# Where the mean of |w| of a binarized FFN weight is computed in an 8-core attention and FFN kernel

## The chip, the cores and the metric

One Trainium2 chip, 8 cores, each with its own share of the work and no exchange between them. The metric is the device time in microseconds of the slowest core. The number shown is the median of three runs of the kernel before.

## The reference

The input is x (1 x 8192 x 2048). A layernorm gives xn. One branch is causal attention in a sliding window of 1024 with 16 heads of 128 and tanh soft-capping at 30, then Wo. The other is a linear layer whose weight is binarized: each row of the weight is replaced by its signs times the mean of its absolute values, and SiLU follows. The output is x + attention * SiLU(FFN).

```python
def binarize_weight(w):
    alpha = jnp.mean(jnp.abs(w), axis=1, keepdims=True)      # one number per output feature
    bw = jnp.where(w >= 0, 1.0, -1.0) * alpha
    return bw
xn = _layernorm(x, axis=-1)
s = _L0_attn_ref(xn, Wq, Wk, Wv, Wo)
g = _silu(jnp.einsum('bsi,oi->bso', xn, binarize_weight(weight)) + bias)
x = x + s * g
```

## The kernel before

Each core computes 1024 rows of the output and needs the 1024 rows before them for keys and values, so it works on a slab of 2048 rows. Every engine has its order of work written out by hand; semaphores join them.

**Start.** Sixteen blocks of x are loaded, normalized (VectorE, ScalarE, GpSimd), transposed on TensorE and stored as `xn_fm` in bf16. The first pair of heads is projected in between.

**Head pairs.** `g` counts pairs of heads, 0 to 7. In the stage of pair g, TensorE computes 20 projection tiles `T = 20 g + t` (t = 0 to 7 keys, 8 to 15 values, 16 to 19 queries, 16 or 32 matmuls each) and after each tile one step of the attention of pair g - 1: `scores` in steps 0 to 17 and `values` after steps 6, 10, 15 and 19. VectorE, in the same order, evicts each tile from one of two PSUM banks (`bank_free` holds TensorE until the tile before last has been evicted), then does `masks` (steps 5, 9, 14, 18) or `norm` (6, 10, 15, 19). ScalarE does tanh and exp of the scores. SP issues a DMA transpose of each normalized result (L155). GpSimd's queue loads the weights into a ring of five slots, cast from float32 to bf16 on the way; each load waits for the tile that frees its slot.

**FFN.** Four output blocks `ob` of 512 features, each with 8 tiles of 128 rows (L384 to L400). The attention of the last pair runs in the first 20 of the steps. The weight lies transposed, inputs over partitions. `absacc` (L508) sums |w| over the 16 input chunks of each partition into `acc`, 8 VectorE instructions per block. TensorE then multiplies `acc` by a matrix full of 1/2048 (L389, float32), which sums over partitions and leaves alpha, one number per column, in all 128 rows. VectorE copies it to `alpha_b`, and multiplies each tile by it (L603); GpSimd adds the bias, ScalarE takes tanh, VectorE finishes the gate (L583). `signs` (L520) replaces w by +-0.5 in place. The reductions of block 0 stand in the last pair, those of block ob + 1 after each tile of block ob, and both sign instructions of block ob + 1 behind the last tile of block ob.

**Output.** 32 tiles of the Wo product (L410), each multiplied by its gate (L620) and added to a 128 x 512 piece of x, `xr`, loaded by SP (L168).

Of the kernel before, what the change touches and what calls it, by code (L numbers as in the profile page):

```python
# [7 lines left out]
F32 = mybir.dt.float32  # L8
# [3 lines left out]
ALU = mybir.AluOpType  # L12
# [18 lines left out]
    "pv_mm", "rc_done", "norm_done", "o_tr", "abs_acc", "sgn_done", "bias_half", "u_done",  # L31
    "th_done", "z_done", "out_done", "x_log",
)
SEM_RINGS = {"x_ld": NXB, "w_ld": NW, "bias_ld": 4, "xr_ld": 4, "y_st": 4}


def build_nc():
# [7 lines left out]
    wo = nc.dram_tensor("wo", [4, 128, 16, 512], F32, kind="ExternalInput").ap()  # L45
    biasb = nc.dram_tensor("biasb", [128, D], F32, kind="ExternalInput").ap()
# [21 lines left out]
    acc = nc.alloc_sbuf_tensor("acc", [128, 2, 512], F32)  # L68
# [3 lines left out]
    def at(t):  # L72
        return nc.lookup_mloc(t).addr
# [6 lines left out]
    bias_sb = nc.alloc_sbuf_tensor_at("bias_sb", [128, 3, 512], F32, offset=at(k_fm[0]))  # L80
    ubuf = nc.alloc_sbuf_tensor_at("ubuf", [128, 2, 512], F32, offset=at(v_aug[0]))
# [62 lines left out]
    def prog_sync(e):  # L144
# [4 lines left out]
        e.dma_start(out=bias0[:], in_=biasb[:, 0:512]).then_inc(R["bias_ld"][0], 16)  # L149
        for U in range(32):  # L150
            e.wait_ge(S["norm_done"], U + 1)
            if U >= 1:
                e.wait_ge(S["o_tr"], 16 * U)
            g, h, qB = U // 4, (U // 2) % 2, U % 2
            e.dma_start(out=o_fm[:, 2 * g + h, qB * 512:qB * 512 + 512].rearrange("p (j q) -> p j q", q=128),  # L155
                        in_=o_nm[:, U % 2].rearrange("p j d -> p (j d)"),
                        transpose=True).then_inc(S["o_tr"], 16)
            if U == 27:

                for ob in range(1, 4):  # L160
                    e.dma_start(out=bias_sb[:, ob - 1], in_=biasb[:, ob * 512:ob * 512 + 512]).then_inc(
                        R["bias_ld"][ob], 16)
# [96 lines left out]
    def prog_tensor(e):  # L259
# [124 lines left out]
        for ob in range(4):  # L384
            T = T_ffn(ob, 0)
            bank_free(T)
            e.wait_ge(S["abs_acc"], 8 * (ob + 1))
            for i in range(2):
                m = e.matmul(pr_ps[:, T % 2], meanm[:], acc[:, i], start=(i == 0), stop=(i == 1))  # L389
# [98 lines left out]
    def prog_vector(e):  # L488
# [19 lines left out]
        def absacc(ob, k):  # L508

            half, c0 = k // 4, 128 * (k % 4)  # L510
            if k % 4 == 0:
                n = w_f(ob, half)
                e.wait_ge(R["w_ld"][n % NW], w_val(n))
            if k == 0 and ob >= 1:
                e.wait_ge(S["proj_mm"], T_ffn(ob - 1, 0) + 1)
            w = w_half(w_f(ob, half))[:, :, c0:c0 + 128].rearrange("p a b -> p b a")
            e.tensor_reduce(acc[:, half, c0:c0 + 128], w, axis=AX.X, op=ALU.add,  # L517
                            apply_absolute_value=True).then_inc(S["abs_acc"], 1)

        def signs(ob, half):  # L520
            e.wait_ge(S["abs_acc"], 8 * ob + 4 * half + 4)
            w = w_tile(w_f(ob, half))
# [35 lines left out]
        for g in range(1, NG):  # L558
            p = g % 2
            for t in range(20):  # L560
# [13 lines left out]
                attention(g - 1, t)  # L574
                if g == 7:
                    if t < 8:
                        absacc(0, t)
                    elif t < 10:
                        signs(0, t - 8)
# [6 lines left out]
        for ob in range(4):  # L586
# [7 lines left out]
            attention(7, 9 * ob)  # L594
            for tc in range(8):
# [11 lines left out]
                if ob < 3:  # L607
                    absacc(ob + 1, tc)
            if ob < 3:
                signs(ob + 1, 0)  # L610
                signs(ob + 1, 1)
# [28 lines left out]
def _prep_in_maps(L0_attn_x, L0_attn_Wq, L0_attn_Wk, L0_attn_Wv, L0_attn_Wo,  # L640
# [12 lines left out]
    wf_b = blk(L0_ffn_weight, 512)  # L653
    biasb = np.ascontiguousarray(np.broadcast_to(
# [7 lines left out]
    for c in range(8):  # L662
# [3 lines left out]
        else:  # L666
# [6 lines left out]
            "biasb": biasb, "vcol": vc, "trih": tri, "identh": ident, "meanh": meanm,  # L673
# [10 lines left out]
```

## Time and profile before

| what | value |
|---|---|
| median of three runs | 1000.18 us (999.07 to 1000.35) |
| profiled execution, device time | 1002.25 us |
| its span, slowest core (core 7) | 1000.7 us |
| its span, fastest core (core 1) | 989.1 us |
| TensorE, VectorE, ScalarE, GpSimd busy | 94%, 36%, 36%, 11% of the span |
| mean granted TensorE clock, core 7 | 0.991 |
| one pair of heads | 85.4 us |
| FFN, from the first mean matmul to the first Wo matmul | 725.8 to 871.9 us |

The profile is of one execution and one core. "Busy" is time in which an instruction runs; the waits give, for an engine and a line, how long the engine stood before that line and which engine's result ended the wait. The granted clock is 1.00 at 2.4 GHz and lower where part of the time was spent at 1.2 GHz.

### The profile page before, as it was taken

How to read it: one execution, taken by the hardware profiler on the slowest of the kernel's cores; microseconds unless marked ns; L12 is line 12 of the kernel's file. 1: busy time of each engine (PE TensorE's matmuls, PEld its weight loads, DVE VectorE, ACT ScalarE, POOL GpSimd, SP SyncE). 2: the span in 40 equal slices, each digit the busy share in tenths (PEclk: the TensorE clock that was granted, in tenths of full speed). 3: DMA queues.
4: the chain of work that ended last, by engine and by line, in shares of the span. 5: the costliest groups of instructions: out<-in, count | busy, mean ns of one | idle time of the engine just before them, and what ended most of it. 6: DMA issues, size and time to landing. Idle time of an engine off the chain costs nothing.

```text
span 1000.7 us, 16197 instructions; the slowest of 8 cores (989.1 to 1000.7 us)
## 1 busy us (share of the span) xinstructions
PE 939.5 (94%) x6416; PEld 573.0 (57%) x6416; DVE 364.8 (36%) x732; ACT 361.9 (36%) x406; POOL 111.2 (11%) x112
## 2 busy tenths in 40 slices
PE   0499999999999999999999999999998988989998
PEld 0376547855864875685586578558644543434343
DVE  1772012222232222222222222363268887332433
ACT  0466254434434443442544344344365621100000
POOL 0545000000000000000000000000033334400000
PEclk9999999999999999999999999999999999999899
DMA  8796542140222322204122220402244163298763
GB/s 257 162 298 142 90 80 48 23 79 11 44 49 48 54 48 49 41 13 77 20 54 48 48 48 12 90 6 48 49 80 64 37 122 52 33 175 171 179 201 127
DMA packets 35915, 81.96 MB, mean 82 GB/s; under 512 B 19712, under 2 KB 19968, under 8 KB 28672
## 3 DMA queue, kind: packets, MB, share of 16 engines
q0 software_dynamic: 5760, 41.95, 25.4%
q1 hardware_dynamic: 29504, 38.81, 13.5%
q8 instruction: 52, 0.85, 0.3%
q10 hardware_dynamic: 576, 0.17, 0.1%
q14 instruction: 23, 0.19, 0.1%
HBM read 110.27 MB, written 8.39 MB: 119 GB/s over the span
## 4 chain that ended last, share of the span: by engine, by line
PE 88%; DMA 7%; DVE 3%; issue 1%; POOL 0%; ACT 0%; ACTq 0%; DVEq 0%; SPq 0%; POOLq 0%
PE pr_ps L291 23%; PE pr_ps L281 22%; PE pr_ps L300 11%; PE pr_ps L397 10%; PE pr_ps L410 8%; PE o_ps L335 6%; PE s_ps L320 5%; DMA xr<-xs 3%; DMA vcol_sb<-vcol 2%; DMA wring<-wv 2%; PE s_ps L273 1%; PE s_ps L323 1%; DVE acc L517 1%; PE pr_ps L389 1%; DVE xn_fm L583 0%
## 5 line engine op out<-in xcount | busy, mean ns | idle before, releaser
L438 ACT ACTIVATE s_ps<-s_ps 128x1024 f32<-128x1024 f32 x144 | 145.2, 1008 | 343.3 <-PE s_ps L320 203.1
L291 PE MATMUL pr_ps<-wring,xn_fm 128*128 128x256 bf16 x2048 | 235.3, 274 | 5.3 <-DMA wring<-wv 5.3
L281 PE MATMUL pr_ps<-xn_fm,wring 128*128 128x512 bf16 x1024 | 231.3, 379 | 0.0
L291 PEld LDWEIGHTS pr_ps<-wring,xn_fm 128*128 128x128 bf16 x2048 | 200.2, 98 | 35.7 <-issue 5.5
L281 PEld LDWEIGHTS pr_ps<-xn_fm,wring 128*128 128x128 bf16 x1024 | 99.0, 98 | 111.5
L444 ACT ACTIVATE ebuf<-s_ps 128x1024 bf16<-128x1024 f32 x144 | 147.5, 1024 | 21.2 <-ACT s_ps L438 0.9
L410 PE MATMUL pr_ps<-wring,o_fm 128*128 128x512 bf16 x512 | 116.6, 392 | 8.1 <-DVE om L620 8.1
L397 PE MATMUL pr_ps<-wring,xn_fm 128*128 128x512 bf16 x512 | 114.2, 380 | 0.6 <-DVE wring L523 0.4
L300 PE MATMUL pr_ps<-xn_fm,wring 128*128 128x512 bf16 x512 | 114.1, 379 | 0.0
L565 DVE CAST k_fm<-pr_ps 128x512 bf16<-128x512 f32 x56 | 38.7, 692 | 178.5 <-PE pr_ps L281 178.5
L568 DVE CAST v_aug<-pr_ps 128x512 bf16<-128x512 f32 x56 | 38.7, 692 | 156.9 <-PE pr_ps L291 156.9
L410 PEld LDWEIGHTS pr_ps<-wring,o_fm 128*128 128x128 bf16 x512 | 51.2, 100 | 73.3 <-issue 16.5
L397 PEld LDWEIGHTS pr_ps<-wring,xn_fm 128*128 128x128 bf16 x512 | 49.9, 98 | 61.1 <-issue 3.6
L300 PEld LDWEIGHTS pr_ps<-xn_fm,wring 128*128 128x128 bf16 x512 | 49.8, 98 | 58.7
L320 PE MATMUL s_ps<-q_fm,k_fm 128*128 128x512 bf16 (+3 forms) x288 | 80.7, 344 | 0.0
L335 PEld LDWEIGHTS o_ps<-v_aug,ebuf 128*128 128x128 bf16 x1152 | 68.1, 97 | 6.6 <-issue 0.2
L335 PE MATMUL o_ps<-v_aug,ebuf 128*128 128x129 bf16 x1152 | 70.6, 219 | 0.0
L517 DVE TENSOR_REDUCE acc<-wring 128x128 f32<-128x1024 bf16 x32 | 61.3, 1914 | 0.0
L273 PE MATMUL s_ps<-ident,xn_tm 128*128 128x128 bf16 x256 | 20.1, 241 | 33.8 <-POOL xn_tm L190 30.3
L496 DVE BATCH_NORM_STATS2 stats<-xbuf 128x6 f32<-128x512 f32 x64 | 39.6, 681 | 20.3 <-DMA xbuf<-xs 20.2
L572 DVE CAST q_fm<-pr_ps 128x512 bf16<-128x512 f32 x28 | 19.4, 692 | 73.8 <-PE pr_ps L300 73.8
L234 POOL TENSOR_TENSOR ubuf<-ubuf,bias_sb 128x512 f32<-128x512 f32 x24 | 36.1, 1503 | 68.2 <-DVE ubuf L603 68.2
(43 smaller groups left out, 420.1 us busy)
## 6 DMA issues: line engine op xcount, KB each, us to landing
xbuf<-xs SPq DMA_DIRECT2D x16, 1024.0 KB, 15.2
wring<-wv POOLq DMA_DIRECT2D x8, 1024.0 KB, 9.9
wring<-wk POOLq DMA_DIRECT2D x8, 1024.0 KB, 9.9
wring<-wq POOLq DMA_DIRECT2D x8, 1024.0 KB, 9.8
wring<-wf POOLq DMA_DIRECT2D x8, 1024.0 KB, 10.2
wring<-wo POOLq DMA_DIRECT2D x8, 1024.0 KB, 14.7
xr<-xs SPq DMA_DIRECT2D x32, 256.0 KB, 5.8
y<-out_st SPq DMA_DIRECT2D x32, 256.0 KB, 3.4
```

The source lines that it names most:

```text
L281: m = e.matmul(pr_ps[:, T % 2], w[:, dk, oc * 128:oc * 128 + 128], xn_fm[:, dk, nb * 512:nb * 512 + 512], start=(dk == 0), stop=(dk == 15))
L291: m = e.matmul(pr_ps[:, T % 2, c * 256:c * 256 + 256], xn_fm[:, dk, rows:rows + 128], w[:, dk], start=(dk == 0), stop=(dk == 15))
L300: m = e.matmul(pr_ps[:, T % 2], w[:, dk, oc * 128:oc * 128 + 128], xn_fm[:, dk, 1024 + nb * 512:1024 + nb * 512 + 512], start=(dk == 0), s ...
L320: m = e.matmul(bank[:, 0:cut], k_fm[p][:, h, (kc + s) * 128:(kc + s + 1) * 128], q_fm[p][:, h, q0:q0 + cut], start=True, stop=True)
L335: m = e.matmul(o_ps[:, j, 0:129], ebuf[:, 9 * qB + slot_of(c), j * 128:j * 128 + 128], v_aug[p][:, 4 * qB + c, h, 0:129], start=(c == j), ...
L397: m = e.matmul(pr_ps[:, T % 2], xn_fm[:, dk, 1024 + tc * 128:1024 + tc * 128 + 128], w_half(w_f(ob, dk // 8))[:, dk % 8], start=(dk == 0), ...
L410: m = e.matmul(pr_ps[:, T % 2], o_fm[:, dk, tc * 128:tc * 128 + 128], w_half(w_o(ob, dk // 8))[:, dk % 8], start=(dk == 0), stop=(dk == 15))
L438: e.activation(s_ps[:, b:b + 2], s_ps[:, b:b + 2], AF.Tanh, scale=float(SCALE / CAP)).then_inc(S["tanh_done"], 1)
L444: e.activation(ebuf[:, 2 * k:2 * k + 2], s_ps[:, b:b + 2], AF.Exp, scale=float(CAP)).then_inc(S["exp_done"], 1)
L496: m = e.bn_stats(stats[:, t % 2, 6 * c:6 * c + 6], xbuf[t % NXB][:, 512 * c:512 * c + 512])
L517: e.tensor_reduce(acc[:, half, c0:c0 + 128], w, axis=AX.X, op=ALU.add, apply_absolute_value=True).then_inc(S["abs_acc"], 1)
L565: m = e.tensor_copy(k_fm[p][:, oc, nb * 512:nb * 512 + 512], pr_ps[:, T % 2])
```

## The change

alpha is no longer taken from the transposed bf16 weight. A second copy of the weight, `wfr`, in its natural order (a row is an output feature) and in float32, is loaded in 32 pieces of 128 rows x 1024 columns into one buffer `nat`. SP issues these loads between its transposes, five per pair; each waits for the reduction of the piece before. VectorE reduces a piece with one instruction (`abs_rows`) after tiles 3, 6, 9, 13 and 18 of the pairs 1 to 7, until the 32 are done (in pair 7 at tile 6). So each partition holds the sum of one row. Both halves are added (tile 9 of pair 7). To bring the sums along the free axis and into all partitions, VectorE multiplies the identity by each column of sums (`diagonals`, four 128 x 128 blocks for an output block), and TensorE multiplies these blocks by the matrix of 1/2048, 128 columns each. The diagonals of block 0 stand at tile 19 of pair 7, those of block ob + 1 at the head of block ob. The signs of block 0 move to tiles 10 and 11 of pair 7, those of block ob + 1 to tiles 3 and 6 of block ob.

```diff
@@ -65,7 +66,8 @@
     vcol_sb = nc.alloc_sbuf_tensor("vcol_sb", [128, 16, 1], BF16)
     stats = nc.alloc_sbuf_tensor("stats", [128, 2, 24], F32)
     mv = nc.alloc_sbuf_tensor("mv", [128, 16, 6], F32)
-    acc = nc.alloc_sbuf_tensor("acc", [128, 2, 512], F32)
+    nat = nc.alloc_sbuf_tensor("nat", [128, 1024], F32)
+    asum = nc.alloc_sbuf_tensor("asum", [128, 2, 16], F32)
     alpha_b = nc.alloc_sbuf_tensor("alpha_b", [128, 512], F32)
     bias0 = nc.alloc_sbuf_tensor("bias0", [128, 512], F32)
@@ -78,6 +80,7 @@
     xn_tm = nc.alloc_sbuf_tensor_at("xn_tm", [128, NXT, D], BF16, offset=at(ebuf))
     bias_sb = nc.alloc_sbuf_tensor_at("bias_sb", [128, 3, 512], F32, offset=at(k_fm[0]))
+    diag = nc.alloc_sbuf_tensor_at("diag", [128, 4, 128], F32, offset=at(k_fm[0]) + 6144)
     ubuf = nc.alloc_sbuf_tensor_at("ubuf", [128, 2, 512], F32, offset=at(v_aug[0]))
     tbuf = nc.alloc_sbuf_tensor_at("tbuf", [128, 2, 512], F32, offset=at(v_aug[0]) + 4096)
     xr = nc.alloc_sbuf_tensor_at("xr", [128, 4, 512], F32, offset=at(k_fm[1]))
@@ -147,7 +150,21 @@
                 e.wait_ge(S["xn_done"], t - NXB + 1)
             e.dma_start(out=xbuf[t % NXB][:], in_=xs[t * 128:(t + 1) * 128, :]).then_inc(R["x_ld"][t % NXB], 16)
         e.dma_start(out=bias0[:], in_=biasb[:, 0:512]).then_inc(R["bias_ld"][0], 16)
+        def nat_load(k):
+
+            if k >= 1:
+                e.wait_ge(S["abs_row"], k)
+            e.dma_start(out=nat[:], in_=wfr[(k // 2) * 128:(k // 2) * 128 + 128,
+                                           (k % 2) * 1024:(k % 2) * 1024 + 1024]).then_inc(R["nat_ld"][0], 16)
+
         for U in range(32):
+            if U < 28:
+
+                k = 5 * (U // 4) + (0 if U % 4 == 0 else U % 4 + 1)
+                if k < 32:
+                    nat_load(k)
+                if U % 4 == 0 and k + 1 < 32:
+                    nat_load(k + 1)
             e.wait_ge(S["norm_done"], U + 1)
             if U >= 1:
                 e.wait_ge(S["o_tr"], 16 * U)
@@ -384,9 +401,9 @@
         for ob in range(4):
             T = T_ffn(ob, 0)
             bank_free(T)
-            e.wait_ge(S["abs_acc"], 8 * (ob + 1))
-            for i in range(2):
-                m = e.matmul(pr_ps[:, T % 2], meanm[:], acc[:, i], start=(i == 0), stop=(i == 1))
+            e.wait_ge(S["diag_set"], ob + 1)
+            for j in range(4):
+                m = e.matmul(pr_ps[:, T % 2, j * 128:j * 128 + 128], meanm[:], diag[:, j], start=True, stop=True)
             m.then_inc(S["proj_mm"], 1)
             attention(7, 9 * ob)
             e.wait_ge(S["sgn_done"], 2 * (ob + 1))
@@ -505,21 +522,21 @@
             m = e.tensor_copy(v_aug[1][:, :, h, 128:129], vcol_sb[:])
         m.then_inc(S["ones_set"], 1)
-        def absacc(ob, k):
-
-            half, c0 = k // 4, 128 * (k % 4)
-            if k % 4 == 0:
-                n = w_f(ob, half)
-                e.wait_ge(R["w_ld"][n % NW], w_val(n))
-            if k == 0 and ob >= 1:
-                e.wait_ge(S["proj_mm"], T_ffn(ob - 1, 0) + 1)
-            w = w_half(w_f(ob, half))[:, :, c0:c0 + 128].rearrange("p a b -> p b a")
-            e.tensor_reduce(acc[:, half, c0:c0 + 128], w, axis=AX.X, op=ALU.add,
-                            apply_absolute_value=True).then_inc(S["abs_acc"], 1)
+        def abs_rows(k):
+
+            e.wait_ge(R["nat_ld"][0], 16 * (k + 1))
+            e.tensor_reduce(asum[:, k % 2, k // 2:k // 2 + 1], nat[:], axis=AX.X, op=ALU.add,
+                            apply_absolute_value=True).then_inc(S["abs_row"], 1)
+
+        def diagonals(ob):
+            for j in range(4):
+                m = e.tensor_scalar(diag[:, j], ident[:], asum[:, 0, 4 * ob + j:4 * ob + j + 1], None, ALU.mult)
+            m.then_inc(S["diag_set"], 1)
         def signs(ob, half):
-            e.wait_ge(S["abs_acc"], 8 * ob + 4 * half + 4)
-            w = w_tile(w_f(ob, half))
+            n = w_f(ob, half)
+            e.wait_ge(R["w_ld"][n % NW], w_val(n))
+            w = w_tile(n)
             e.tensor_scalar(w, w, 0.0, 0.5, ALU.is_ge, ALU.subtract).then_inc(S["sgn_done"], 1)
         def masks(g, u):
@@ -572,11 +589,21 @@
                     m = e.tensor_copy(q_fm[p][:, oc, qb * 512:qb * 512 + 512], pr_ps[:, T % 2])
                 m.then_inc(S["ev_dve"], 1)
                 attention(g - 1, t)
+                if t in (3, 6, 9, 13, 18):
+                    k = 5 * (g - 1) + (3, 6, 9, 13, 18).index(t)
+                    if k < 32:
+                        abs_rows(k)
                 if g == 7:
-                    if t < 8:
-                        absacc(0, t)
-                    elif t < 10:
-                        signs(0, t - 8)
+                    if t == 9:
+                        e.wait_ge(S["abs_row"], 32)
+                        e.tensor_tensor(asum[:, 0], asum[:, 0], asum[:, 1], ALU.add).then_inc(S["abs_sum"], 1)
+                    elif t in (10, 11):
+                        signs(0, t - 10)
+                    elif t == 19:
+                        e.wait_ge(S["abs_sum"], 1)
+
+                        e.wait_ge(S["s_mm"], 18 * 7)
+                        diagonals(0)
         def gate(n):
             e.wait_ge(S["th_done"], n + 1)
@@ -592,6 +619,8 @@
             if ob >= 1:
                 gate(8 * ob - 1)
             attention(7, 9 * ob)
+            if ob < 3:
+                diagonals(ob + 1)
             for tc in range(8):
                 n = 8 * ob + tc
                 T = T_ffn(ob, 1 + tc)
@@ -604,11 +633,8 @@
                 attention(7, 9 * ob + 1 + tc)
                 if tc >= 1:
                     gate(n - 1)
-                if ob < 3:
-                    absacc(ob + 1, tc)
-            if ob < 3:
-                signs(ob + 1, 0)
-                signs(ob + 1, 1)
+                if ob < 3 and tc in (3, 6):
+                    signs(ob + 1, tc // 6)
         gate(31)
         for n in range(32):
             ob, tc = n // 8, n % 8
```

## Rows read from the trace of the kernel before

**Rows 1.** The page, part 1: busy time, share of the span, instructions
```profile
PE 939.5 (94%) x6416; PEld 573.0 (57%) x6416; DVE 364.8 (36%) x732; ACT 361.9 (36%) x406; POOL 111.2 (11%) x112
```

**Rows 2.** What TensorE waited for, core 7: total, times, longest
```profile
PE pr_ps L389 <- DVE acc L517: 9.4, 3, 3.4
...
PE pr_ps L410 <- DVE om L620: 8.1, 2, 4.2
```

**Rows 3.** Timeline of TensorE where FFN blocks start: start, duration, what
```profile
725.77 1.93 PE L389 MATMUL pr_ps<-acc,meanm 128*128 128x512 f32 x4
727.54 0.22 PE L320 MATMUL s_ps<-q_fm,k_fm 128*128 128x128 bf16 x1
...
727.98 3.62 PE L397 MATMUL pr_ps<-wring,xn_fm 128*128 128x512 bf16 x16
...
764.27 1.96 PE L389 MATMUL pr_ps<-acc,meanm 128*128 128x512 f32 x4 [3.00 <-DVE acc L517]
...
766.81 3.61 PE L397 MATMUL pr_ps<-wring,xn_fm 128*128 128x512 bf16 x16
...
805.15 1.96 PE L389 MATMUL pr_ps<-acc,meanm 128*128 128x512 f32 x4 [3.00 <-DVE acc L517]
807.53 3.61 PE L397 MATMUL pr_ps<-wring,xn_fm 128*128 128x512 bf16 x16 [0.43 <-DVE wring L523]
...
840.79 3.13 PE L389 MATMUL pr_ps<-acc,meanm 128*128 128x512 f32 x4 [3.42 <-DVE acc L517]
843.72 28.35 PE L397 MATMUL pr_ps<-wring,xn_fm 128*128 128x512 bf16 x128
```

**Rows 4.** Window of one pair: us; PE, PEld, DVE, ACT, POOL busy; clock; DMA
```profile
213.70:299.10 85.40, 85.40 (x642) 56.35 (x640) 21.66 (x60) 36.58 (x36) 1.58 (x3) 1.00 0.25 44
```

**Rows 5.** Groups by line, core 7: shapes, count, busy, mean ns, idle before
```profile
L335 PE MATMUL o_ps<-v_aug,ebuf 128*128 128x129 bf16 x1152 | 70.6, 219 | 0.0
L335 PEld LDWEIGHTS o_ps<-v_aug,ebuf 128*128 128x128 bf16 x1152 | 68.1, 97 | 6.6 <-issue 0.2
L517 DVE TENSOR_REDUCE acc<-wring 128x128 f32<-128x1024 bf16 x32 | 61.3, 1914 | 0.0
...
L496 DVE BATCH_NORM_STATS2 stats<-xbuf 128x6 f32<-128x512 f32 x64 | 39.6, 681 | 20.3 <-DMA xbuf<-xs 20.2
...
L533 DVE TENSOR_TENSOR ebuf<-ebuf,tri 128x128 bf16<-128x128 bf16 x128 | 23.0, 242 | 0.0
...
L389 PEld LDWEIGHTS pr_ps<-acc,meanm 128*128 128x128 f32 x16 | 2.9, 199 | 13.0 <-issue 13.0
```

**Rows 6.** The same view at the start of block 3
```profile
839.00:845.00 6.00, 4.21 (x8) 1.47 (x9) 4.83 (x5) 0.63 (x1) 2.90 (x3) 0.72 0.53 83
```

**Rows 7.** Timeline, VectorE and weight loads where blocks 0, 1 and 3 start
```profile
726.33 0.69 DVE L548 TENSOR_TENSOR o_nm<-o_ps,rcol 128x512 bf16<-128x512 f32 x1
...
764.24 0.30 PEld L389 LDWEIGHTS pr_ps<-acc,meanm 128*128 128x128 f32 x2 [3.46 <-issue]
...
838.75 1.89 DVE L517 TENSOR_REDUCE acc<-wring 128x128 f32<-128x1024 bf16 x1
```

**Rows 8.** The chain that ended last, one piece of a pair
```profile
250.81 3.49 PE pr_ps L291 x32
```

**Rows 9.** Timeline of GpSimd, the second weight load of a pair
```profile
280.45 0.53 POOL L181 DMA_DIRECT2D wring<-wk  x1 [32.93 <-PE pr_ps L291]
```

**Rows 10.** The weight loads (L181), core 7
```profile
DMA to landing us min/median/max: 9.0/10.1/19.6
```

**Rows 11.** The loads of xr, core 7
```profile
DMA to landing us min/median/max: 2.7/5.8/17.3
```

**Rows 12.** Timeline of TensorE on core 5, start of block 1
```profile
764.39 3.75 PE L389 MATMUL pr_ps<-acc,meanm 128*128 128x512 f32 x4 [3.00 <-DVE acc L517]
...
768.79 2.53 PE L397 MATMUL pr_ps<-wring,xn_fm 128*128 128x512 bf16 x7
```

**Rows 13.** What TensorE waited for, core 1
```profile
PE pr_ps L410 <- DVE om L620: 2.8, 2, 2.3
```

More of the change, by code:

```diff
@@ L30 @@
     "ones_set", "proj_mm", "ev_act", "ev_dve", "s_mm", "tanh_done", "exp_done", "mask_done",
-    "pv_mm", "rc_done", "norm_done", "o_tr", "abs_acc", "sgn_done", "bias_half", "u_done",
+    "pv_mm", "rc_done", "norm_done", "o_tr", "abs_row", "abs_sum", "diag_set", "sgn_done", "bias_half", "u_done",
     "th_done", "z_done", "out_done", "x_log",
 )
-SEM_RINGS = {"x_ld": NXB, "w_ld": NW, "bias_ld": 4, "xr_ld": 4, "y_st": 4}
+SEM_RINGS = {"x_ld": NXB, "w_ld": NW, "bias_ld": 4, "nat_ld": 1, "xr_ld": 4, "y_st": 4}
 def build_nc():
@@ L45, in build_nc @@
     wo = nc.dram_tensor("wo", [4, 128, 16, 512], F32, kind="ExternalInput").ap()
+    wfr = nc.dram_tensor("wfr", [D, D], F32, kind="ExternalInput").ap()
     biasb = nc.dram_tensor("biasb", [128, D], F32, kind="ExternalInput").ap()
@@ L653, in _prep_in_maps @@
     wf_b = blk(L0_ffn_weight, 512)
+    wfr = np.ascontiguousarray(np.asarray(L0_ffn_weight, dtype=np.float32))
     biasb = np.ascontiguousarray(np.broadcast_to(
@@ L672, in _prep_in_maps @@
             "xs": xsc, "wq": wq_b, "wk": wk_b, "wv": wv_b, "wf": wf_b, "wo": wo_b,
-            "biasb": biasb, "vcol": vc, "trih": tri, "identh": ident, "meanh": meanm,
+    "wfr": wfr, "biasb": biasb, "vcol": vc, "trih": tri, "identh": ident, "meanh": meanm,
         })
```

## The prediction

> **What bounds the kernel now.** I read the page first: the span is 1000.7 us on the slowest core and 989.1 on the fastest, and TensorE is busy 94% of it, VectorE 36% [rows 1]. So only what TensorE stands idle for, or what it does less of, can move the time. Then the list of what TensorE waited for: two entries touch the FFN and what follows. It waited 9.4 us in 3 waits, the longest 3.4, for the last sum of |w| of the next output block (L517), and 8.1 us in 2 waits in the output stage, behind loads of xr (L620) [rows 2]. The timeline of TensorE at the four starts of an FFN block comes third [rows 3]: the reader is to see that block 0 starts its mean matmuls at once (725.77), and that blocks 1 to 3 start them after 3.00, 3.00 and 3.42 us of idleness. That is VectorE's queue at a block's end: the product with alpha, the gate, the eighth reduction of 1.9 us, and only then does TensorE have its operand. Last come the head pairs. One pair takes 85.40 us, VectorE is busy 21.66 us of it, ScalarE 36.58, the DMA engines a share of 0.25, and TensorE was never idle [rows 4]. A profile of one execution: the device time of it was 1002.25 us, its span 1000.7 us, so some 1.5 us lie around the span; the median of the runs shown, 1000.18 us, is 2.1 us below. I work the sum against the profiled execution and take the same difference off the median.
>
> **Part 1, the reductions leave the FFN.** Removed are 32 reductions of 1914 ns, 61.3 us of VectorE [rows 5]. Of these the 8 of block 0 lay in the last pair beside matmuls, and cost nothing. Of the other 24, 21 lie inside a block, where VectorE was ready before the next tile; the last of each block is what TensorE waits for. With them gone, the operand of a block's mean matmuls is written a whole block earlier (four diagonals, after the attention step at the head of the previous block), so the three waits go: 3.00 + 3.00 + 3.42 = **9.4 us** [rows 3]. Next late after the wait would be the bank: the mean needs the bank of the tile before last, which is evicted one tile earlier, so nothing is late. The two sign instructions of a block (1.22 us each) are moved from the block's end to tiles 3 and 6 of it. At those tiles VectorE then has a product (0.69), a gate (0.71) and a sign, 2.6 us in a tile of 3.45 us or more, and no masks fall on these two tiles: hidden. At a block's end they had a cost, since the first tile of weights had to wait. From the start of the mean to the first weight matmul block 1 takes 764.27 to 766.81 = 2.54 us, block 0 takes 725.77 to 727.98 = 2.21: 0.33 lost. In block 2 no scores stand between: 805.15 to 807.53 = 2.38 against 727.54 - 725.77 = 1.77: 0.61 lost. Together **0.9 us** [rows 3].
>
> Block 3 shows a further loss. Its four mean records take 840.79 to 843.72 = 2.93 us for the same work as the 1.77 of block 0, and the 128 weight matmuls behind them 28.35 us, where 16 of block 0 take 3.62, 0.17 of it the tail of the last one, so 8 x 3.45 + 0.17 = 27.8 for 128. The window 839 to 845 has a granted clock of 0.72, after 3.42 us in which the engine did nothing: part of it at 1.2 instead of 2.4 GHz [rows 3, 6]. Without the wait I expect full clock: 1.16 + 0.5 = **1.7 us**.
>
> **Part 2, the mean matmuls.** Before: 2 matmuls of 512 columns in float32, recorded as 4, 1.77 us. After: 4 matmuls of 128 columns, so 8 records, each with its own weight load. The columns are half. At full overlap a record takes a quarter of the 0.43 us of a long one (1.77 / 4 = 0.44), so 8 x 0.11 = 0.9 us. The two loads that start at 764.24 take 0.30 us together while one takes 0.20, so a load can follow a load after some 0.11 us [rows 5, 7]. At the other end nothing overlaps: 8 x (0.20 + 0.11) = 2.5 us. The nearest row of short matmuls with a load each is the values': 1152 of 129 columns in 70.6 us, 61 ns each although their loads are shown with 97 ns [rows 5], so loads do overlap there; I take 1.1 us. Gain 4 x (1.8 - 1.1) = **2.8 us**, between 3.6 and -2.8.
>
> The Trainium skill, "TensorE: Matmul & The Clock Gate", section "Weight-path perf modes — Fast Weight Load (FWL) and DoubleRow", says that the fast weight load is off for FP32. The trace agrees in so far as a float32 load has 199 ns in the mean and a bf16 load 97 [rows 5]. By that rule doubling the number of loads is the expensive part of this edit, and its result is the second rival below.
>
> **Part 3, a new wait in block 0.** The first diagonals are made at tile 19 of the last pair, behind the last normalization of the attention step, and TensorE has only the 36 value matmuls there, on which that normalization itself waits. Before, the mean started at 725.77, at the end of the values; VectorE's normalization ended at 726.33 + 0.69 = 727.02. Four tensor_scalars of 128 x 128 come behind it. Four masks of that shape take 0.62 us in one go (mean 242 ns each and overlapping, so 0.24 and three steps of 0.13); I take 0.65 (up to 4 x 0.24 = 0.97), and 0.15 from the end of a VectorE result to the matmul (before block 3, 838.75 + 1.89 to 840.79) [rows 3, 5, 7]. The mean then starts at 727.02 + 0.65 + 0.15 = 727.82 us, **2.1 us later** (to 2.4). Queued behind it on TensorE is the attention step, whose scores ScalarE gets 2 us later; it is busy 43% of a pair [rows 4], so it catches up. The diagonals of blocks 1 to 3 stand behind the alpha copy, a gate and, in blocks 1 and 2, masks: the queue ends 0.5 us after the first weight tile does, which delays one product by that much and TensorE not at all, since the bank is wanted a tile later. The same places get a clock question: can 2 us of idleness cost the clock? It would cost 1 to 2 us (part 1); I take none, as three waits of about 3 us on this core show none at two of them.
>
> **Part 4, what is added to the pairs.** 32 loads of 128 x 1024 float32 (512 KB, 16.8 MB in all) on SP's queue, 5 in a pair, and 32 reductions on VectorE. Cost of a reduction: the old one has as many elements per partition, with a stride, at 1914 ns; two statistics instructions of 512 float32 take 2 x 681 = 1.36 us [rows 5], part of it their fixed cost twice. It lies between 1.1 and 1.9; I take 1.2. 5 x 1.2 = 6 us of VectorE per pair, in 64 us that it is idle [rows 4].
>
> There is one buffer, so load k + 1 is issued after reduction k, and SP stands in its queue meanwhile. That wait sits ahead of SP's wait for the next normalization; the reduction comes first in VectorE's order each time, so no transpose is held. The time that matters is from the issue to the reduction that wants it. Tile 9 of a pair starts at 250.81, so tile 7, two of 3.9 us before, at 243.0, behind values 0; their norm and the reduction of tile 6 end at about 245.5, when the third load is issued. Its reduction stands at tile 9, which ends at 254.3, with eviction and masks to 256.2: 10.7 us [rows 8]. The fifth is issued at tile 15 behind a transpose, about 284.8, and wanted at about 295.6: 10.8 us. The other three have 10 us and more with no weight load beside them, or some 13. A 1 MB weight load takes 10.1 us, a 256 KB xr 5.8, each as median, so I put 512 KB between them, 4 to 8 us, and up to 11 with a weight load in front (the one issued at 280.45 ends at about 290.6; then 4.5 more make 295.1) [rows 9 to 11]. Even late rows have more cover: a bank is wanted two tiles after its own. For the third load TensorE stands only if the reduction starts too late for an eviction ahead of tile 12, which starts at 250.81 + 3 x 3.93 + 2.05 of values = 264.65; less 0.69 and 1.9 that is 262.1, which is 16.6 us after the issue; for the fifth after 302.6 (the first scores of the next pair, one tile behind 213.70 + 85.40 = 299.10, want all evictions) - 2.6 = 300.0, 15.2 us. So I count **nothing** for the pairs. The price with that cover gone is in the first rival.
>
> **Sum.** 9.4 + 0.9 + 1.7 + 2.8 - 2.1 = 12.7 us less. 1002.25 - 12.7 = 989.6 for an execution like the profiled one; from the median 1000.18 it is **987.5 us**. Its own range, with the bounds of the mean matmuls left to the rivals and 1 us for clocks: 984.5 to 990.5.
>
> **The rivals.**
> 1. *Rows arrive late, slower than before.* The worst landings in the trace are 17.3 us for an xr of 256 KB and 19.6 us for a weight load [rows 10, 11], where two weight loads had been issued together. If the third and the fifth load of a pair landed at 19.6, TensorE would stand 19.6 - 16.6 = 3.0 and 19.6 - 15.2 = 4.4 us, over six pairs some 44 us: 1000.2 - 12.7 + 44 = 1032. It decides from 12.7 / 12, about 1 us beyond the cover for each of these loads. For it: one buffer, the same DMA engines, eight cores reading the same rows. Against it: the share of DMA in a pair is 0.25, and in the pairs never two weight loads at once. 5%.
> 2. *The short mean matmuls don't overlap their loads.* 2.5 us for a block in place of 1.1, so 4 x 1.4 = 5.6 us given back: 993.1. For it: 199 ns per load. Against it: the two loads within 0.30 us. 15%.
> 3. *More clock comes back.* On core 5, span 999.1, block 1's mean to first weight matmul took 764.39 to 768.79 = 4.40 us against 2.54 on core 7 [rows 3, 12]. If the slowest core is one that lost its clock at all three waits, the gain has 2 x 1.9 more: 983.8. 15%.
> 4. *The output stage gives some back.* Its 8.1 us of waits are 2.8 on core 1, the fastest [rows 2, 13]; what xr meets there is the weight loads, its own and other cores'. With cores closer together in time the slowest may lose 4 us more: 991.5. 12%.
>
> **How the numbers follow.** Forecast 53%, rivals 5, 15, 15 and 12%. The likeliest time is 987.5. The range 982.5 to 993.5 takes in the second to the fourth rival and leaves out the first and what I misjudge in the clock. A measurement of this kernel tells 0.2% (2 us) from no change; even rivals 2 and 4 together end at 997.1. Faster 93%, same 2%, slower 5%.
>
> **What would show it.** In the profile after: the waits of TensorE for VectorE before the mean of blocks 1 to 3 are gone, one of about 2 us stands before block 0's; the mean takes 1.1 us in each block (2.5: rival 2); a pair still takes 85.4 us and no wait for VectorE stands in it (else rival 1); the reduction's mean is 1.1 to 1.4 us and VectorE's waits for the rows are short; the granted clock at the blocks' starts is 1.00. The prediction is wrong if TensorE waits anywhere in the pairs, or if the waits of the output stage (8.1 us) grow by more than 2 us.

## The result, and the profile after

The changed kernel took 986.31 us (median of 5 runs) beside 999.28 us (5 runs) of the kernel before; the ratio is 0.9856 with an interval of 0.9839 to 0.9874. Forecast were 987.5 in a range of 982.5 to 993.5. Medians here and below are over all runs and the ratios over undisturbed ones only, as some runs of most kernels are over 2% longer because the cores of one die get a lower clock: two of these five are, and without them the changed kernel's median is 984.67. The two medians are 13.0 us apart; by the ratio 14.4 us are gone, and that is the figure to set beside the 12.7 of the sum.

The profiled execution took 984.67 us. From its page, the first line and part 1:

```profile
span 983.1 us, 16333 instructions; the slowest of 8 cores (972.3 to 983.1 us)
PE 931.2 (95%) x6432; PEld 573.9 (58%) x6432; DVE 351.0 (36%) x749; ACT 361.7 (37%) x406; POOL 108.4 (11%) x112
```

VectorE's busy time fell by only 14 us against [rows 1], from 364.8 to 351.0: 22.6 us of reductions less, the signs 6.7 us more. The rest is the diagonals and other small work. That the gain is where VectorE's work stands, and not how much of it there is, experiment 3 will show. The list of what TensorE waited for (total us, times, longest), to set beside [rows 2]:

```profile
PE pr_ps L427 <- DVE om L646: 6.3, 2, 5.4
PE pr_ps L308 <- DMA wring<-wv: 4.9, 1, 4.9
...
PE pr_ps L406 <- DVE diag L533: 2.0, 1, 2.0
PE o_ps L352 <- DVE ebuf L555: 0.7, 1, 0.7
```

The 9.4 us for the reduction are gone. Two entries are new: 2.0 us for the diagonals, which the prediction has, and 0.7 us for masks, which it has not. The 4.9 us for a load of `wv` stand in the start, at 45 us, and were 5.3 before. The timeline of TensorE at the four block starts answers [rows 3] (start, duration, instruction; the idle time before it in brackets):

```profile
728.21 1.13 PE L406 MATMUL pr_ps<-diag,meanm 128*128 128x128 f32 x8 [2.01 <-DVE diag L533]
729.18 0.22 PE L337 MATMUL s_ps<-q_fm,k_fm 128*128 128x128 bf16 x1
...
762.75 1.05 PE L406 MATMUL pr_ps<-diag,meanm 128*128 128x128 f32 x8
763.64 0.22 PE L337 MATMUL s_ps<-q_fm,k_fm 128*128 128x128 bf16 x1
...
799.26 1.05 PE L406 MATMUL pr_ps<-diag,meanm 128*128 128x128 f32 x8
800.15 3.62 PE L414 MATMUL pr_ps<-wring,xn_fm 128*128 128x512 bf16 x16
...
830.71 1.05 PE L406 MATMUL pr_ps<-diag,meanm 128*128 128x128 f32 x8
831.89 27.79 PE L414 MATMUL pr_ps<-wring,xn_fm 128*128 128x512 bf16 x128
859.51 20.67 PE L427 MATMUL pr_ps<-wring,o_fm 128*128 128x512 bf16 x95
```

The mean takes 763.64 - 762.75 = 0.89 us where it took 1.77. The head pairs did not move. The window of one pair answers [rows 4], its columns the same:

```profile
213.70:299.10 85.40, 85.40 (x644) 56.43 (x642) 27.25 (x65) 36.60 (x36) 1.58 (x3) 1.00 0.35 75
```

The FFN stage, from the start of the first mean to the first Wo matmul, is the cleanest measure, since the length of the start and of the output stage varies between cores. Read from the same two rows on each core of each profile:

| kernel | stage length on the eight cores, us | mean |
|---|---|---|
| before | 146.1 to 150.0 | 148.4 |
| changed (without the 2.01 us ahead of it) | 131.3 on five cores (one 131.45), 133.0 on three | 132.0 |

With the 2.01 us that now stand ahead of the stage, it is 14.4 us shorter in the mean, as much as the ratio gives for the whole kernel. In the two profiled executions 1002.25 - 984.67 = 17.6 us lie between the times: on their slowest cores the stage and the wait ahead of it gave 146.1 - 133.3 = 12.8, and the output stage 128.8 - 123.6 = 5.2. The output stage of core 7 before was the longest of the eight by over 5 us, so these 5.2 can't be put down to the change.

### The profile page after: what moved, and what is told of

It is laid out like the page before. It is cut to its first block, busy times and chain, and to the rows that moved or that the text cites. A ratio compares the mean times of both kernels' runs of the same rounds, so it can differ in the third digit from the quotient of the medians.

```text
span 983.1 us, 16333 instructions; the slowest of 8 cores (972.3 to 983.1 us)
## 1 busy us (share of the span) xinstructions
PE 931.2 (95%) x6432; PEld 573.9 (58%) x6432; DVE 351.0 (36%) x749; ACT 361.7 (37%) x406; POOL 108.4 (11%) x112
## 4 chain that ended last, share of the span: by engine, by line
PE 90%; DMA 7%; DVE 1%; issue 1%; ACT 1%; POOL 0%; ACTq 0%; SPq 0%; DVEq 0%; POOLq 0%
PE pr_ps L308 23%; PE pr_ps L298 22%; PE pr_ps L317 11%; PE pr_ps L414 11%; PE pr_ps L427 8%; PE o_ps L352 7%; PE s_ps L337 5%; DMA xr<-xs 3%; DMA vcol_sb<-vcol 2%; DMA wring<-wv 2%; PE s_ps L290 1%; PE s_ps L340 1%; DVE om L646 0%; PE pr_ps L406 0%; DVE stats L513 0%
## 5 line engine op out<-in xcount | busy, mean ns | idle before, releaser
L308 PEld LDWEIGHTS pr_ps<-wring,xn_fm 128*128 128x128 bf16 x2048 | 200.8, 98 | 35.8 <-issue 5.2
L461 ACT ACTIVATE ebuf<-s_ps 128x1024 bf16<-128x1024 f32 x144 | 147.5, 1024 | 21.2 <-ACT s_ps L455 0.9
L427 PE MATMUL pr_ps<-wring,o_fm 128*128 128x512 bf16 x512 | 112.7, 383 | 6.3 <-DVE om L646 6.3
L632 DVE TENSOR_TENSOR ubuf<-pr_ps,alpha_b 128x512 f32<-128x512 f32 x32 | 22.1, 690 | 51.9 <-PE pr_ps L414 51.7
```

The source lines that it names most:

```text
L308: m = e.matmul(pr_ps[:, T % 2, c * 256:c * 256 + 256], xn_fm[:, dk, rows:rows + 128], w[:, dk], start=(dk == 0), stop=(dk == 15))
L427: m = e.matmul(pr_ps[:, T % 2], o_fm[:, dk, tc * 128:tc * 128 + 128], w_half(w_o(ob, dk // 8))[:, dk % 8], start=(dk == 0), stop=(dk == 15))
L461: e.activation(ebuf[:, 2 * k:2 * k + 2], s_ps[:, b:b + 2], AF.Exp, scale=float(CAP)).then_inc(S["exp_done"], 1)
```

## The experiments

The ratios are to the kernel before, run beside them on the same chip. Its median was 997.0 to 998.5 us there, while the expectations below set out from 1000.18 or 986.3; so the ratio is what tells.

**1. The first diagonals at tile 18.**

```diff
-                    elif t == 19:
+                    elif t == 18:
                         e.wait_ge(S["abs_sum"], 1)
                         e.wait_ge(S["s_mm"], 18 * 7)
                         diagonals(0)
```

> The changed kernel with the first diagonals one step earlier, at tile 18 of the last pair, behind masks that wait for no matmul of that tile. Theory A (the 2.01 us wait of TensorE at block 0 is the new wait of the change, and the end of the values stage has nothing else late): the wait goes, and with it the low clock that follows it on three of eight cores: 2.0 us less on every core, about 984.3, ratio to before 0.985. Rival B (the diagonals' time is only moved: VectorE is late for the eviction of tile 19 or for the normalization, and TensorE waits there): 986.3, the same as the changed kernel, with a new wait of 0.5 to 2 us before the first scores of block 0.

980.47 us, ratio 0.9824 (0.9809 to 0.984). TensorE's list has no entry for L406 any more, and nothing came in its place. The stage is 131.3 to 131.45 us on all eight cores: in the changed kernel three cores had 133.0, and in a second profiled execution of it (experiment 8) three again. On one of these, core 3 of the changed kernel, the mean's eight records take 1.51 us in place of 1.13, and the window behind them has a granted clock of 0.66. First the timeline, then the window (the clock is the third number from the end):

```profile
728.60 1.51 PE L406 MATMUL pr_ps<-diag,meanm 128*128 128x128 f32 x8 [2.01 <-DVE diag L533]
```

```profile
728.00:733.00 5.00, 4.40 (x19) 2.72 (x20) 1.92 (x8) 1.79 (x2) 0.00 (x0) 0.66 0.94 183
```

So 2.0 us of idleness cost 1.7 us of clock besides, on three cores of eight. Theory A holds: the saving is 2.0 on every core and 3.7 on three, 2.6 in the mean. By the ratios it is 3.2 us, and the 0.985 that was expected lies just outside the interval.

**2. The masks ahead of the gate, as well.**

```diff
+            attention(7, 9 * ob)
             if ob >= 1:
                 gate(8 * ob - 1)
-            attention(7, 9 * ob)
             if ob < 3:
                 diagonals(ob + 1)
```

> As the run with diagonals at tile 18, and in the FFN blocks the masks ahead of the gate of the block's first step. Theory A (the 0.72 us wait of TensorE for the masks in block 2 comes from VectorE standing 1.28 us at the gate for ScalarE's tanh ahead of the masks): that wait goes, 0.7 us more, about 983.6. Rival B (the masks themselves are late because of exp): the wait stays, 984.3.

979.53 us, ratio 0.9812 (0.9797 to 0.9826). The ratio doesn't tell this kernel from the one before it, as the intervals overlap, but the stage does: 130.4 us on all eight cores, 0.9 to 1.1 less. The 0.7 us wait for the masks is gone: theory A. In the changed kernel's timeline of block 2 one sees where it came from: VectorE stood 1.28 us at a gate for ScalarE, with the masks queued behind it.

```profile
800.49 0.69 DVE L618 COPY alpha_b<-pr_ps 128x512 f32<-128x512 f32 x1
...
802.46 0.69 DVE L610 SCALAR_TENSOR_TENSOR xn_fm<-tbuf,ubuf 128x512 bf16<-128x512 f32 x1 [1.28 <-ACT tbuf L492]
803.07 0.62 DVE L550 TENSOR_TENSOR ebuf<-ebuf,tri 128x128 bf16<-128x128 bf16 x4
...
804.49 2.21 PE L352 MATMUL o_ps<-v_aug,ebuf 128*128 128x129 bf16 x36 [0.72 <-DVE ebuf L555]
```

**3. Only the waits put back.**

```diff
             e.wait_ge(S["diag_set"], ob + 1)
+            if ob >= 1:
+                e.wait_ge(S["tail"], ob)
...
+                if ob < 3 and tc == 7:
+                    e.wait_ge(S["sgn_done"], 2 * (ob + 2))
+                    w = w_half(w_f(ob + 1, 1))[:, :, 384:512].rearrange("p a b -> p b a")
+                    e.tensor_reduce(nat[:, 0:128], w, axis=AX.X, op=ALU.add,
+                                    apply_absolute_value=True).then_inc(S["tail"], 1)
```

> The changed kernel with one old reduction (1.9 us) put back behind each block's last gate, and TensorE's mean of blocks 1 to 3 waiting for it; its result is not used. Theory A (the part of the gain that came from the waits is the waits themselves plus a lower clock after them): the three waits are back at 3.0, 3.0 and 3.4 us = 9.4, and with low clock after them on most cores 2 to 4 us more: 996 to 999.5. Rival B (the waits were hidden by something else, such as the order of VectorE's gates, so that the shorter mean is most of the gain): under 991.

997.92 us, ratio 0.9998 (0.9987 to 1.0009): the whole gain is gone, although the short mean, the moved signs and the second copy of the weight are all in place. The waits are those of the kernel before. TensorE's list, its timeline, and windows around two of them, all on core 0:

```profile
PE pr_ps L408 <- DVE nat L643: 9.4, 3, 3.4
```

```profile
764.06 2.05 PE L408 MATMUL pr_ps<-diag,meanm 128*128 128x128 f32 x8 [2.99 <-DVE nat L643]
...
842.69 2.04 PE L408 MATMUL pr_ps<-diag,meanm 128*128 128x128 f32 x8 [3.43 <-DVE nat L643]
```

```profile
762.00:775.00 13.00, 10.94 (x70) 6.95 (x71) 6.03 (x19) 6.14 (x8) 3.58 (x4) 0.74 0.73 137
...
842.00:848.00 6.00, 5.31 (x17) 3.08 (x18) 1.83 (x3) 0.62 (x1) 0.93 (x2) 0.50 0.62 111
```

The mean's records take 2.05 us in place of 1.05, and the window from 842 has a granted clock of 0.50, all of it at the low level of 1.2 GHz. The stage is 141.9 to 149.5 us on the eight cores, where 131.3 + 9.4 - 0.7 = 140.0 would do at full clock (the changed kernel's wait for masks is in none of these lists). So the low clock costs 1.9 to 9.5 us, 5.6 in the mean; on cores 0, 2 and 3 some of it, 1.7 us each, stands behind the 2.0 us wait of block 0. Against the changed kernel's ratio the kernel is 1.4% longer, some 14 us, for 9.4 us of waits. Theory A holds; its 2 to 4 us for the clock were too few.

**4. The signs back at the block's end.**

```diff
-                if ob < 3 and tc in (3, 6):
-                    signs(ob + 1, tc // 6)
+                if ob < 3 and tc == 7:
+                    signs(ob + 1, 0)
+                    signs(ob + 1, 1)
```

> The changed kernel with both sign instructions back at the end of each block. Theory A (the sign move is needed for the gain: with the reduction gone the signs are what is late next): from a block's last matmul VectorE has 0.1 + 0.69 + 0.68 + 2 x 1.22 (2.29 for one that meets GpSimd's addition) = 3.9 to 5.0 us, TensorE has 0.9 of mean and 0.4 of scores ahead of the first weight matmul: 2.6 to 3.7 us in blocks 1 and 2, 3 to 4 in block 3: 8 to 11 us more and some low clock, 995 to 998. Rival B (signs cost what the prediction's part 1 counted for them, 0.9 us in all): 987.2.

1000.46 us, ratio 1.0021 (1.001 to 1.0033). TensorE waited 11.2 us for the signs:

```profile
PE pr_ps L414 <- DVE wring L540: 11.2, 3, 4.2
```

The mean of each block starts at once, and then the first weight matmul stands. Without moving the signs the change would have gained nothing. Theory A holds in kind, and is short in size: the waits are just above its 8 to 11 us, and the time is above its 995 to 998. What it had too small is the low clock: in the stage (146.4 to 148.6 us) every core has a stretch of it behind each of the three waits, and two cores one behind the 2.0 us wait of block 0. The shortfall of the granted clock from 1.00, times the length, summed over windows of 2 us, is 5.1 to 6.9 us in the stage.

**5. The pieces of the weight loaded twice, and three times.**

```diff
+            for r in range(2):
+                if r > 0:
+                    e.wait_ge(R["nat_ld"][0], 16 * (2 * k + r))
-            e.dma_start(out=nat[:], in_=wfr[(k // 2) * 128:(k // 2) * 128 + 128,
+                e.dma_start(out=nat[:], in_=wfr[(k // 2) * 128:(k // 2) * 128 + 128,
...
```

The reduction's wait counts two copies per piece; the second kernel has three.

> The changed kernel, each piece of the weight loaded twice into the same buffer, the second copy issued when the first has landed: 33.5 MB in place of 16.8, and the reduction waits for the second. Theory A (the pairs have cover of 15 to 17 us from the issue to the point where TensorE stands, against a landing of 5.8): with 2 x 5.8 = 11.6 us VectorE waits about 1 to 2 us for the third and fifth piece, TensorE for nothing: 986.3, within 1 us. Rival B (TensorE stands as soon as a reduction is late for its tile, or the traffic itself disturbs the pairs): 1 us or more for two to five pieces of a pair, over 996.

984.07 us, ratio 0.9871 (0.9853 to 0.9889), beside 0.9856 for one copy. The two intervals overlap. VectorE now waits 27.3 us for the pieces, eight times, which is 3.4 us each and more than the 1 to 2 expected; TensorE waits for no reduction, mask or eviction in the pairs on any core. Theory A holds for TensorE.

> The same with three copies of each piece one after another, 50.3 MB: 3 x 5.8 = 17.4 us from issue to landing, more beside a weight load. Theory A (the cover ends at 16.6 us for the third and 15.2 us for the fifth piece): TensorE now waits in the pairs, about 1 and 2 us for these two, and up to twice that where the copies meet a weight load: 18 to 45 us in all, 1004 to 1030. Rival B (the cover is wider, because the waits of VectorE are caught up over the following tiles): under 990.

1004.85 us, ratio 1.0096 (1.006 to 1.0131). The cover has an end, and theory A has its size: 2.4% or 24 us more than with one copy by the ratios, where 18 to 45 were expected. But not its place: VectorE waits at 26 of the 32 pieces and not at two of a pair. The waits of VectorE for the pieces, and those of TensorE, core 7:

```profile
DVE asum L531 <- DMA nat<-wfr: 112.8, 26, 9.4
...
PE o_ps L355 <- DVE ebuf L558: 12.4, 7, 5.0
...
PE s_ps L340 <- DVE q_fm L592: 2.8, 1, 2.8
PE pr_ps L311 <- DVE v_aug L588: 1.3, 2, 0.8
```

Three quarters of TensorE's wait on this core is for masks, which stand behind a late reduction in VectorE's order and ahead of the values matmuls. The prediction took its cover from the banks and from the first scores; these are 1.3 and 2.8 us. The other cores differ (on core 6 the banks have 9.9 us and the masks 6.0): over all eight, masks have 63 of 115 us, banks 27 and scores 25.

**6. The signs held until GpSimd's addition is done.**

```diff
                 if ob < 3 and tc in (3, 6):
+                    e.wait_ge(S["u_done"], n + 1)
                     signs(ob + 1, tc // 6)
```

> The changed kernel, each sign instruction of the FFN blocks held until GpSimd's addition of the same tile is done. Theory A (a sign instruction took 2.29 us in place of 1.22 because it ran beside GpSimd's addition): all eight take 1.22 us. Rival B (it is the read of a weight slot while TensorE reads another, or the DMA): they keep 2.29. The time stays within 1 us of the changed kernel either way, since these tiles have room.

983.92 us, one run. The line's group of the changed kernel, and of this one:

```profile
L540 DVE TENSOR_SCALAR wring<-wring 128x4096 bf16<-128x4096 bf16 x8 | 16.2, 2022 | 0.0
```

```profile
L540 DVE TENSOR_SCALAR wring<-wring 128x4096 bf16<-128x4096 bf16 x8 | 9.8, 1224 | 7.8 <-POOL ubuf L251 7.8
```

All eight take 1.22 us: theory A. In the changed kernel the six in the FFN blocks ran beside GpSimd's addition of 1.58 us and took 2.29. The kernel gains nothing by it: the stage is 0.5 us longer on every core, and TensorE waits 0.4 us at the start of block 3 for the product that stands behind the later sign, and 0.9 in place of 0.7 for masks.

**7. No second copy: the kernel before, with its reductions one tile earlier.**

```diff
                 if ob < 3:
-                    absacc(ob + 1, tc)
-            if ob < 3:
-                signs(ob + 1, 0)
-                signs(ob + 1, 1)
+                    if tc == 0:
+                        absacc(ob + 1, 0)
+                    if tc < 7:
+                        absacc(ob + 1, tc + 1)
+                    if tc == 5:
+                        signs(ob + 1, 0)
+                    if tc == 7:
+                        signs(ob + 1, 1)
```

> The kernel before, without the second copy of the weight: only the order is changed, the old reductions of the next block start one tile earlier (two after tile 0, none after tile 7) and the first sign instruction stands after tile 5, the second after tile 7. Theory A (what the change gains is mostly the place of the reduction, not where its data come from): the mean never waits; what is late next is the second sign, 0.1 + 0.69 + 0.68 + 1.22 to 2.29 = 2.7 to 3.8 us after the last matmul, less 1.77 of mean and 0.43 of scores: 0.5 to 1.6 us in each of 3 blocks. 9.4 of waits become 1.5 to 4.8, and some low clock goes too: 6 to 9 us less, 991 to 994. Rival B (VectorE has no room for 5 us in tiles 0 and 5, beside masks and norms): it gives back as much in waits for masks or banks, 997 to 1002.

989.42 us, ratio 0.9915 (0.9891 to 0.9939): 8.5 us less by the ratio, in theory A's range. The stage is 137.8 to 140.6 us, and the granted clock in it is 1.00 on all eight cores. The waits, core 3:

```profile
PE pr_ps L397 <- DVE wring L523: 2.2, 3, 1.3
PE pr_ps L389 <- DVE acc L517: 1.7, 3, 0.7
```

So some 60% of the change's gain (8.5 of 14.4 us) is to be had by order alone. Theory A's "the mean never waits" missed: it waits 0.5 to 0.7 us, three times, although the reduction is a tile earlier. VectorE is busy 30.6 of the 35.8 us from 763.7 to 799.5, so there is little room left in a block.

**8. The changed kernel again, and kernel 2 again, on one chip.**

> The changed kernel unchanged, on the same chip as the next two, so that they can be set against it directly and not only by their ratios to the kernel before. Ratio to before 0.9856 within 0.2%; the median some 983 if the kernel before is at 997 here.

984.68 us, ratio 0.9859 (0.9836 to 0.9883), as expected.

> Once more the kernel with the first diagonals at tile 18 and the masks ahead of the gate. Theory A (the wait of 2.01 us at block 0, the 0.72 us wait for the masks in block 2 and the low clock that follows the first on some cores are all that it removes): 2.7 to 4.5 us less than the changed kernel on the same chip. Rival B (the ratios of 0.9824 and 0.9812 against 0.9856 came from the chips, not the kernels): less than 1 us.

978.11 us, ratio 0.98 (0.9775 to 0.9826). It is 6.6 us below the changed kernel by the medians. In the stage, which is 130.4 us on all eight cores, and the wait ahead of it the saving is 2.01 + 0.9 us on five cores and 2.01 + 2.6 on three, 3.6 in the mean. The other 3.0 us of the medians lie outside the stage, and what they are stays open. Theory A holds for the stage; the medians are outside its 2.7 to 4.5.

**9. Six buffers for the pieces of x.** On top of kernel 2:

```diff
-        for n in range(32 + 2):
+        for n in range(6):
+            xr_load(n)
+        for m in range(32):
+            e.wait_ge(S["out_done"], m + 1)
+            if m + 6 < 32:
+                xr_load(m + 6)
...
```

> The same with six buffers for the pieces of x in the output stage (two of them in the buffer of the weight's rows, which is idle by then), all six loaded ahead of the stage; before, the fourth piece waits in SP's queue behind the first store. Theory A (TensorE's waits of 2 to 8 us for VectorE at the first and second set of weight loads of the output stage are pieces of x that land after 17 us behind 2 x 1 MB): six tiles of 3.45 us are 21 us of cover, the waits go, and with them some low clock: 3 to 7 us less than without, 973 to 977. Rival B (the loads of x are late whenever weights are loaded, however deep the ring, as the stage is bound by DMA): the waits move to later tiles, less than 1 us.

977.54 us, ratio 0.9784 (0.9762 to 0.9805), beside 0.98 of kernel 2 with an overlapping interval: not told apart. In the two profiled executions the output stage is 2.1 us shorter in the mean of the cores (116.6 against 118.7). TensorE's waits in the output stage are 0 to 2.9 us on the eight cores, where kernel 2 had 2.0 to 3.7, and VectorE's list on core 4, the slowest, shows what is late now:

```profile
DVE out_st L657 <- DMA y<-out_st: 15.4, 5, 7.0
```

No load of x is waited for; the stores are, whose ring has still four buffers. Neither theory as put: with the deeper ring the loads of x are in time, and the stores are late, which go through the same DMA queue (6.1 us to landing in the median, 3.4 in kernel 2). What six store buffers would bring was not tried.

## Why the prediction was right, and which of its steps missed

**The waits.** Forecast 9.4 us gone, and gone they are; experiment 3 puts the same waits back, and with them the time of the kernel before.

**The gaps ahead of the first weights**, 0.9 us, went too. That is the worth of the sign move only as long as the reduction stands before it: experiment 4 shows 11.2 us of waits once the reduction is away. The prediction had the move right and its price too small, since it priced it with the cover that the change removes.

**The mean matmuls.** I took 1.1 us for a block in a range of 0.9 to 2.5; measured is 0.89, the lower end. Loads and matmuls overlap: the eight loads and the eight records of a block (830.71 to 831.76) run side by side.

```profile
830.50 1.08 PEld L406 LDWEIGHTS pr_ps<-diag,meanm 128*128 128x128 f32 x8
```

Eight float32 loads in 1.08 us are 0.13 us each with the first one's latency, although a load is shown with 0.19 in the mean. The gain is 4 x 0.88 = 3.5 us in place of 2.8, and rival 2 is refuted. The Trainium skill, "TensorE: Matmul & The Clock Gate", section "Weight-path perf modes — Fast Weight Load (FWL) and DoubleRow", has the fast weight load off for FP32. The trace agrees in the longer load, 0.19 us against 0.10 for bf16, but that length did not set the time of the mean.

**The new wait at block 0.** Forecast 2.1, measured 2.01. Its parts are off by as little: the four diagonals took 0.87 us where I had 0.65, and from their end at 728.07 to the matmul it is 0.14.

```profile
726.59 0.69 DVE L565 TENSOR_TENSOR o_nm<-o_ps,rcol 128x512 bf16<-128x512 f32 x1
727.20 0.87 DVE L533 TENSOR_SCALAR diag<-ident,asum 128x128 f32<-128x128 bf16 x4
```

TensorE was free at 728.21 - 2.01 = 726.20, so the sum is 0.39 to the normalization's start (I had 0.56), 0.61 to the diagonals' (0.69), 0.87 and 0.14. That this wait costs no clock, the prediction's assumption, was wrong on three cores of eight by 1.7 us (experiment 1); the slowest core of this profile, core 1, was not among them.

**What VectorE does at a block's end.** The prediction said that the queue of blocks 1 and 2 delays a product and TensorE not at all. This step missed: it looked at the bank and not at the masks in the same queue, for which the values matmuls waited 0.72 us in block 2 (experiment 2).

**The signs at tiles 3 and 6.** The prediction called them hidden, at 1.22 us each. Six of them take 2.29 (experiment 6), and one is not hidden. At tile 6 of block 2 product, gate and sign fill 827.60 to 831.09, 3.5 us, so the product that frees the bank for block 3 is late:

```profile
828.80 2.29 DVE L540 TENSOR_SCALAR wring<-wring 128x4096 bf16<-128x4096 bf16 x1
...
831.05 0.69 DVE L632 TENSOR_TENSOR ubuf<-pr_ps,alpha_b 128x512 f32<-128x512 f32 x1
```

It ends at 831.74, and block 3's first weight matmul starts at 831.89, 1.18 us after the mean where block 2's starts 0.89 after it: **0.3 us** lost, which the sum does not have.

**The clock.** On core 7 of before against core 1 of after, block 3's 128 matmuls fell from 28.35 to 27.79 us, and the stretch from the mean to them from 2.93 to 1.18. Of these 0.56 + 1.75 = 2.3 us, 0.9 belong to the shorter mean, and 0.3 were given back at the bank; so 1.7 came back, as forecast. Not all of it is clock: the signs of before ended only at 842.93,

```profile
840.57 2.36 DVE L523 TENSOR_SCALAR wring<-wring 128x4096 bf16<-128x4096 bf16 x2
```

and would have held the weights by some 0.6 us at full clock too, as in block 2.

What was too small is the term for the kernel as a whole. The prediction read it on core 7, the slowest core of that execution, whose stage is the shortest of the eight (146.1 us; the mean is 148.4). In the stage its granted clock is low in one stretch only, and the shortfall (summed as in experiment 4) is 1.7 us; on cores 0, 1, 3 and 5 it is 6.8. So in the mean of the cores 1.7 + 2.2 us came back, less 0.6 for the three cores that are slow after the new wait: **3.3 us in place of 1.7**. That is rival 3 in part, 1.6 of its 3.8 us. Rival 4 did not come: the output stage's waits were 6.3 us on the slowest core, not more than 8.1.

**The pairs.** Nothing was forecast and nothing is seen: 85.40 us before and after. The reduction takes 1208 ns (I had 1.2), and a piece lands in 5.8 us in the median (group by line, and the landings of the pieces):

```profile
L528 DVE TENSOR_REDUCE asum<-nat 128x1 f32<-128x1024 f32 x32 | 38.7, 1208 | 0.0
```

```profile
DMA to landing us min/median/max: 3.2/5.8/13.2
```

Rival 1's mechanism exists. It needs three copies to show, and then acts through the masks more than through the banks and scores on which the prediction's cover was reckoned.

**The sum.** On core 7 of before against core 1 of after: 9.4 + 0.9 + 1.7 + 3.5 - 2.0 - 0.7 - 0.3 = 12.5, and the stage with the wait ahead of it is 12.8 shorter; 0.3 in blocks 0 and 1 is not assigned. The forecast's 12.7 has one term too small by 0.7 (the mean) and lacks two, of 0.7 (the masks) and 0.3 (the bank). They cancel, which is luck. Over all cores the clock gives 1.6 us more, and 12.8 becomes the measured 14.4; so the forecast was short by 1.7 us, and the step that was mis-sized is the clock. That the medians are 13.0 apart, almost the 12.7 forecast, is luck as well.

## What to carry to other kernels

Where one engine waits at a stage's head for another's last instruction, count what that instruction stands behind and what stands behind it, and move both: here the reduction and the signs had both to go, and with either left in its place the time was that of before (experiments 3 and 4). In this kernel TensorE's waits of two to four microseconds cost up to as much again in low clock, on some cores and not on others, so look at all cores before a wait is priced; the slowest core of one execution can be the one that lost least. When work is put into an engine's idle time, its cover ends at the first result in that engine's order on which somebody waits, here more often masks than a buffer or a bank.

## What the runs showed of the hardware that was not expected

- A VectorE tensor_scalar of 128 x 4096 bf16 takes 1.22 us alone and 2.29 us beside a GpSimd tensor_tensor of 1.58 us (experiment 6). GpSimd's own additions, 1.58 us in the median and at most, were no longer for it.
- After 2.01 us of idleness three cores of eight went to the low clock and lost 1.7 us each, and five did not. With three waits of 3.0 to 3.4 us more, the cores of one execution lost 1.9 to 9.5 us (experiment 3); behind three of 3.3 to 4.2 us every core went low (experiment 4). Waits of 0.4 to 1.6 us at the same places cost no clock on any core (experiment 7).
- 70% more DMA traffic in the head pairs (44 to 75 GB/s on a core, share 0.25 to 0.35) left TensorE's pair at 85.40 us to the hundredth.
